# Attention and FFN on eight cores: groups of projections placed between attention steps by a new rule, another order at the beginning, and an end without memory traffic

### What does this kernel compute?

```python
# x: 16 x 2048 x 1024 float32; heads = 16, head size 64
def attention(x):
    keys = x @ triu(Wk).T; queries = x @ tril(Wq).T; values = x @ Wv.T
    # split into 16 heads of 64
    dot = einsum('bqhs,bkhs->bhqk', queries, keys) / sqrt(64)
    out = einsum('bhqk,bkhs->bqhs', softmax(dot), values)
    return out.reshape(b, t, e) @ Wu.T + bu

def ffn(x):        # weight 1024 x 1024, disha 64 x 1024
    pooled = x.reshape(b, t, 16, 64).sum(axis=-2)
    return einsum('bsd,od->bso', x, weight) + pooled @ disha

x = x + layernorm(attention(layernorm(x)))
x = x + layernorm(ffn(layernorm(x)))
```

### What was edited?

The timetable lays groups one after the other: a group starts two steps or more after the last step of the group before the previous one, takes a length of at least one step, and the rate of the rest is found by bisection so that a stretch is filled. The transposes A and L enter the same sequence when they are due; before, they were inserted afterwards in whole. Stretches begin a little later (14 instead of 13 steps into a window) and gaps are shorter. VectorE's statistics of one tile are two items of the timetable instead of one. At the beginning, tiles 8 to 15 are transposed one after each projection group, and the first exponentials come later. At the end, the attention output of tiles 30 and 31 is copied from psF into wvb0 in place of the way through memory; their second layer norms are transposed into psS0, emptied by ScalarE into tiles of their own, and the FFN goes to psS1 and psS0, from which VectorE reads its statistics and its last sum.

```diff
@@ -54,6 +54,14 @@
         self.head = [[] for _ in range(4)]
         self.tail = []
         self.done = {}
+        self.ends = [-9, -9]
+        self.due = []
+        for n in range(NG // 8 - 1):
+            if n % 2 or 8 * n >= NGL:
+                self.due.append((8 * n + 10, [("A", n)]))
+        for tc in range(NTC):
+            self.due.append((self.ln_step(tc) + 12, [("L", tc, 0), ("L", tc, 1)]))
+        self.due.sort()
         for c in range(4):
             self.head[c] = [("K", 0, 0, c)]
...
@@ -64,11 +72,9 @@
         for b in range(NB):
             for w in range(NW):
                 self.window(b, w)
-        self.insert()
         n0 = NIT - 2
         self.tail = [("A", NG // 8 - 1), ("Y", n0, 0), ("Y", n0, 1), ("Y", n0 + 1, 0),
-                     ("Y", n0 + 1, 1), ("X", n0, 0), ("X", n0, 1), ("F", n0, 0), ("F", n0, 1),
-                     ("X", n0 + 1, 0), ("X", n0 + 1, 1), ("F", n0 + 1, 0), ("F", n0 + 1, 1)]
+                     ("Y", n0 + 1, 1)]
         for g in self.tail:
             self.enter(g)
         self.services()
...
-        return {"V": 0.5, "X": 0.25}.get(g[0], 1.0)
-
-    def spread(self, groups, s0, s1):
-        total = sum(self.parts(g) * self.weight(g) for g in groups)
-        c = 0.0
-        for g in groups:
-            if g[0] == "gap":
-                c += g[1]
-                continue
-            n, run = self.parts(g), {}
-            for i in range(n):
-                s = s0 + int(c / total * (s1 - s0))
-                run.setdefault(s, []).append(i)
-                c += self.weight(g)
+        return {"V": 0.5, "X": 0.28, "L": 0.28, "A": 0.28}.get(g[0], 1.0)
...
+    def lay(self, groups, s0, s1):
+
+
+
+        def attempt(rate):
+            t, ends, due, out = float(s0), list(self.ends), list(self.due), []
+            todo = list(groups)
+            while todo or (due and due[0][0] < s1):
+                if due and due[0][0] <= t:
+                    now = due.pop(0)[1]
+                elif todo:
+                    now = [todo.pop(0)]
+                else:
+                    t = max(t, due[0][0])
+                    continue
+                for g in now:
+                    if g[0] == "gap":
+                        t += g[1]
+                        continue
+                    t = max(t, ends[-2] + 2)
+                    n = self.parts(g)
+                    took = max(n * self.weight(g) / rate, 1.0)
+                    run = {}
+                    for i in range(n):
+                        run.setdefault(int(t + i * took / n), []).append(i)
+                    out.append((g, run))
+                    t += took
+                    ends = [ends[-1], max(run)]
+            return t, ends, due, out
+
+        lo, hi = 0.5, 40.0
+        for _ in range(30):
+            mid = (lo + hi) / 2
+            if attempt(mid)[0] > s1:
+                lo = mid
+            else:
+                hi = mid
+        _, self.ends, self.due, out = attempt(hi)
+        for g, run in out:
+            self.enter(g)
             for s, i in run.items():
                 self.fill[s].append((g, i[0], i[-1] + 1))
-
-    def insert(self):
-        due = {}
-        for n in range(NG // 8 - 1):
-            if n % 2 or 8 * n >= NGL:
-                due.setdefault(8 * n + 10, []).append(("A", n))
-        for tc in range(NTC):
-            due.setdefault(self.ln_step(tc) + 12, []).extend([("L", tc, 0), ("L", tc, 1)])
-        late, inside = [], False
-        for s in range(NG):
-            late += due.get(s, [])
-            row = []
-            for g, lo, hi in self.fill[s]:
-                if not inside:
-                    row += [(a, 0, self.parts(a)) for a in late]
-                    late = []
-                row.append((g, lo, hi))
-                inside = hi < self.parts(g)
-            if not inside:
-                row += [(a, 0, self.parts(a)) for a in late]
-                late = []
-            self.fill[s] = row
-            for g, lo, hi in row:
-                if lo == 0:
-                    self.enter(g)
-                if hi == self.parts(g):
-                    self.done[g] = s
+            self.done[g] = max(run)
...
                     g += [("V", b, p, 4 * (fc % 2) + i) for i in range(4)]
                 if wi:
                     g += late[fc]
-                if g:
-                    lead = 5 if wi == 0 and fc == 0 else 0
-                    self.spread(g, s0 + fc * NST + lead, s0 + (fc + 1) * NST - 1)
+                lead = 5 if wi == 0 and fc == 0 else 0
+                self.lay(g, s0 + fc * NST + lead, s0 + (fc + 1) * NST - 1)
         elif w < 3:
             q = [("Q", b, w + 1, fc) for fc in range(NFC)]
-            self.spread([q[0], q[1], q[2]], s0, s0 + 12)
-            self.spread([*y[0], *y[1], q[3], *x[0], q[4], *f[0], *y[2], *x[1], q[5], *f[1], *y[3],
-                         *x[2], q[6], *f[2], *x[3], q[7], *f[3]], s0 + 13, s0 + 127)
+            self.lay([q[0], q[1], q[2]], s0, s0 + 12)
+            self.lay([*y[0], *y[1], q[3], *x[0], q[4], *f[0], *y[2], *x[1], q[5], *f[1], *y[3],
+                      *x[2], q[6], *f[2], *x[3], q[7], *f[3]], s0 + 14, s0 + 127)
...
                 chain.extend([("Ya", g[1])] if g[2] == 0 else
-                             [("Yb", g[1]), ("Yc", g[1]), ("Yd", g[1]), ("Ye", g[1])])
+                             [(i, g[1]) for i in ("Yb", "Yc", "Yd", "Ye", "Yf")])
...
+        for n in (NIT - 2, NIT - 1):
+            self.dve[-1].extend([("Ta", n), ("Tb", n)])
+            self.pool[-1].append(("rs", "Ta", n))
+            self.sp[-1].append(("out", n))
...
                 _, n, half = g
-                if lo == 0:
+                src, q0 = aot[n % 2], 0
+                if n >= NIT - 2:
+                    src, q0 = wvb[0], (n % 2) * D
+                    if lo == 0:
+                        e.wait_ge(f_ev, tt.at[("A", NG // 8 - 1)] + 1)
+                elif lo == 0:
                     e.wait_ge(ld_ao[n % 2], 16 * (n // 2 + 1))
                     e.wait_ge(ld_wu, 128)
                 for i in range(lo, hi):
-                    m = e.matmul(ps[:, :], aot[n % 2][:, i * 128:(i + 1) * 128],
...
@@ -641,14 +661,15 @@
 
         for tc in range(8):
             turn(tc)
-        for c in range(4):
+        for c in range(2):
+            for i, g in enumerate(tt.head[c]):
+                group(g, 0, tt.parts(g))
+                turn(8 + 4 * c + i)
+            s_step(2 * c)
+            s_step(2 * c + 1)
+        for c in (2, 3):
             for g in tt.head[c]:
                 group(g, 0, tt.parts(g))
-            if c < 2:
-                s_step(2 * c)
-                s_step(2 * c + 1)
-                for tc in range(8 + 4 * c, 12 + 4 * c):
-                    turn(tc)
         e.wait_ge(tr_ev, 2 * NTC)
         for s in range(NG):
             if 2 <= s < NG - 2:
...
+        for k in range(2):
+            n = NIT - 2 + k
+            e.wait_ge(ln2_b, n + 1)
+            if k:
+                e.wait_ge(t_xe, 1)
+            for dc in range(NDC):
+                m = e.matmul(psS[0][:, dc * 128:(dc + 1) * 128], lnb[2][:, dc * 128:(dc + 1) * 128],
+                             idn[:], start=(dc % 4 == 0), stop=True, skip_group_check=True)
+            m.then_inc(t_x, 1)
+            e.wait_ge(t_xe, k + 1)
+            for i in range(NDC):
+                for half in range(2):
+                    m = e.matmul(psS[1 - k][:, half * 512:(half + 1) * 512],
+                                 last[k][:, i * 128:(i + 1) * 128],
+                                 wft[:, i * D + half * 512:i * D + (half + 1) * 512],
+                                 start=(i == 0), stop=(i == NDC - 1))
+            m.then_inc(t_f, 1)
 
 
     def act_program(e):
...
@@ -691,11 +729,16 @@
         for tc in range(NTC):
             if tc + 1 < NTC:
                 normalise(tc + 1)
-            if tc in (8, 9, 12, 13):
-                exp((tc - 8) // 4 * 2 + tc % 2)
+            if tc in (12, 13):
+                exp(tc - 12)
             turned(tc)
+        exp(2)
+        exp(3)
         for s in range(4, NG):
             exp(s)
+        for k in range(2):
+            e.wait_ge(t_x, k + 1)
+            e.activation(last[k][:], psS[0][:, :], AF.Copy).then_inc(t_xe, 1)
 
 
...
@@ -740,9 +783,16 @@
             elif g[0] == "A":
                 k = a_order.index(g[1])
                 w = 128 * tt.parts(g)
-                if k >= 2:
-                    e.wait_ge(st_ob[k % 2], 16 * (k // 2))
-                op = e.tensor_copy(obt[k % 2][:, 0:w], ps[:, 0:w])
+                u, sub, _ = tt.step(8 * g[1])
+                if 8 * g[1] >= NGL and sub:
+                    fc = u % NFC
+                    op = e.tensor_copy(wvb[0][:].rearrange("p (t c) -> p t c", t=2)
+                                       [:, :, fc * 128:(fc + 1) * 128],
+                                       ps[:, 0:w].rearrange("p (t c) -> p t c", t=2))
+                else:
```

(120 more changed lines are left out.)

### Where does the old version spend its time?

How to read it: one execution, slowest core, us unless ns; L and a number is a source line. 1 busy time by engine, 2 the same in 40 slices (tenths; PEclk the granted TensorE clock), 3 DMA queues, 4 the chain that set the end, 5 groups by cost and what they waited for, 6 DMA issues and landing times.

```text
span 1493.3 us, 42492 instructions; the slowest of 8 cores (1485.8 to 1493.3 us)
## 1 busy us (share of the span) xinstructions
PE 1282.7 (86%) x15680; PEld 654.6 (44%) x15680; DVE 768.9 (51%) x1555; ACT 1042.0 (70%) x1073; POOL 121.9 (8%) x237
## 2 busy tenths in 40 slices
PE   3589999898999898899998998899999998888843
PEld 1355555443444344444554455444444444443311
DVE  3423343466656666565444554545545554556644
ACT  4346668986888688787654555699889888786700
POOL 2111100010011000000000000000000000000000
PEclk9789999999999899899999999999999999999976
DMA  7434532422242223522221111031213212021110
GB/s 207 93 36 58 76 52 39 100 67 72 81 125 65 86 73 96 127 66 57 67 51 34 46 19 34 25 83 41 58 40 79 48 45 81 21 69 45 61 49 28
DMA packets 89875, 97.16 MB, mean 65 GB/s; under 512 B 55632, under 2 KB 70992, under 8 KB 89680
## 3 DMA queue, kind: packets, MB, share of 16 engines
q1 hardware_dynamic: 77008, 76.63, 17.4%
q0 software_dynamic: 12672, 17.83, 9.1%
HBM read 82.90 MB, written 29.36 MB: 75 GB/s over the span
## 4 chain that ended last, share of the span: by engine, by line
PE 70%; DVE 12%; issue 8%; ACT 5%; DMA 3%; POOL 1%; DVEq 1%; ACTq 0%; POOLq 0%; SPq 0%
PE psO L532 19%; PE psS L503 17%; PE psF L584 8%; PE psF L620 7%; PE psF L611 7%; ACT pt L687 5%; PE psF L561 4%; PE psF L572 4%; DVE yt L764 1%; PE psF L603 1%; DVE ft L770 1%; DVE lnx L752 1%; DVE kfm L725 1%; DVE ff L917 1%; DMA yt<-x 1%
## 5 line engine op out<-in xcount | busy, mean ns | idle before, releaser
L687 ACT ACTIVATE pt<-psS 128x1024 bf16<-128x1024 f32 x1024 | 1006.4, 1027 | 338.1 <-PE psS L506 312.9
L532 PE MATMUL psO<-vp,pt 128*128 128x65 bf16 x8192 | 441.0, 197 | 1.0 <-issue 0.5
L503 PE MATMUL psS<-qf,kfm 64*128 64x256 bf16 x2048 | 403.7, 278 | 12.0 <-ACT pt L687 11.1
L532 PEld LDWEIGHTS psO<-vp,pt 128*128 128x128 bf16 x8192 | 315.6, 99 | 223.0 <-issue 222.5
L506 PE MATMUL psS<-qf,kfm 64*128 64x256 bf16 x2048 | 405.2, 279 | 1.0 <-issue 1.0
L503 PEld LDWEIGHTS psS<-qf,kfm 64*128 64x128 bf16 x2048 | 115.4, 94 | 313.6 <-issue 303.7
L620 PE MATMUL psF<-wft,lnx 128*128 128x512 bf16 x512 | 167.3, 400 | 24.4 <-DVE lnx L752 17.9
L611 PE MATMUL psF<-wut,aot 128*128 128x512 bf16 x512 | 165.0, 393 | 25.7 <-DMA aot<-o_b 12.8
L584 PE MATMUL psF<-wvb,lnxt 128*128 128x256 bf16 x1024 | 132.3, 275 | 3.4 <-DVE kfm L725 1.7
L506 PEld LDWEIGHTS psS<-qf,kfm 64*128 64x128 bf16 x2048 | 114.0, 94 | 1.5 <-issue 1.3
L572 PE MATMUL psF<-lnxt,wqb 128*128 128x512 bf16 x288 | 93.3, 389 | 18.8 <-DVE lnx L752 9.3
(11 more groups left out here) (65 smaller groups left out, 863.2 us busy)
## 6 DMA issues: line engine op xcount, KB each, us to landing
xt<-x SPq DMA_DIRECT2D x60, 512.0 KB, 3.8
out<-xt SPq DMA_DIRECT2D x32, 512.0 KB, 2.7
aot<-o_b SPq DMA_DIRECT2D x32, 256.0 KB, 4.0
o_b<-obt SPq DMA_DIRECT2D x56, 128.0 KB, 1.8
wvb<-wv POOLq DMA_DIRECT2D x8, 512.0 KB, 7.1
ln_b<-lnt SPq DMA_DIRECT2D x16, 256.0 KB, 2.2
lnxt<-ln_b SPq DMA_DIRECT2D x16, 256.0 KB, 5.0
yt<-x SPq DMA_DIRECT2D x4, 512.0 KB, 8.5
```

The source lines that it names most:

```text
L503: e.matmul(ps[:, i * 256:(i + 1) * 256], kfm[0:64, k0:k0 + 128], qf[0:64, q0:q0 + 256], start=(i == 0), stop=True, tile_position=(0, 0), s ...
L532: m = e.matmul(ps[:, c0:c0 + 65], p[:, h * 512 + i * 256 + qb * 128: h * 512 + i * 256 + (qb + 1) * 128], vp[:, v0:v0 + 65], start=(kc == ...
L687: e.activation(pt[s % 4][:, :], psS[s % 2][:, :], AF.Exp, scale=SCALE).then_inc(p_exp, 1)
```

### What were the times without the change?

| What | Value |
|---|---|
| time, three runs | 1491.6, 1501.33, 1535.23 us; median 1501.33 us |
| time of the profiled execution | 1494.9 us |
| its span, slowest core (core 2) | 1493.3 us |
| TensorE busy (matmul) | 1282.7 us, 86% |
| ScalarE busy | 1042.0 us, 70% |
| VectorE busy | 768.9 us, 51% |
| 0 to 100 us: TensorE, ScalarE, VectorE busy | 52.1, 43.5, 38.3 us |
| 115 to 1400 us: TensorE, ScalarE, VectorE busy | 1171.3, 973.6, 680.5 us |
| 115 to 1400 us: granted TensorE clock | 0.97 |
| 1440 to 1494 us: TensorE, VectorE busy | 22.5, 27.1 us |

### What was predicted before the run?

TensorE was taken as the bound between attention steps, idling mostly for VectorE to empty psF tiles. From 1501 us, 35 (middle), 18 (end) and 10 (beginning) were subtracted, giving 1438 us, range 1410 to 1475 us.

### Faster or slower?

Faster: a run takes 6.1% less time than it did.

The changed kernel took 1404.9 us (median of 4, 1402.2 to 1453.1) against 1497.5 us (median of 4, 1491.6 to 1535.2) before; the ratio of the two is 0.939, 95% interval 0.9352 to 0.9428, so about 92 us less. Ratios, and all times from here on, leave out executions in which the cores of one die ran at a visibly lower granted clock; without them the two kernels stand at 1404.0 us and 1495.5 us in the mean.

A forecast was written before the change was run, and what follows sets the result against it.

The forecast's parts named there:

- The beginning: Start: half of the sixteen tiles turned between projection groups, cutting 37.6 us of TensorE idle before transposes; 10 us gain.
- What bounds the middle: Between attention steps TensorE is the bound, busy 1171.3 of 1285.0 us, idle mostly waiting for VectorE to empty psF tiles.
- some 35 us of the 114 us that TensorE is idle there: Between attention steps: spaced psF groups and shorter statistics pieces remove 35 us; the rest stays as VectorE and exponential waits.
- ScalarE's place: Between attention steps: a 1.03 us softmax step is shorter than a step's matmuls, so ScalarE's idle is mostly its own waiting.
- The end: Last tiles: memory trip goes, 6.7 us, and tile 31's FFN starts another 12 us earlier; in all 18 us.
- The way to the other side: Unit borders: forced spacing delays K or Q groups, scores wait, about 50 us, giving 1523 us; slower chance 0.03.

### Why was the prediction wrong?

It forecast 1438 us in 1410 to 1475 and "faster"; the direction was right and the time, 1404.9 us, lay below the range. Of the 33 us, 25 are the stretch between the fifth and the last exponential, called the middle here, which gained 60 us instead of 35; 5 are the end. The beginning gained 4 us less than forecast. Some 6 us more are the start of the sum: it set out from 1501 us, while the kernel before takes 1495 us where the changed one takes 1404 us.

**What bounds the middle: right in kind.** The main cause of the gain is the distance between groups that share a psF tile. TensorE runs its matmuls in the program's order, so a group placed in or right after the step in which the tile's last group ended holds up the scores behind it until VectorE has emptied the tile; in one such step the next scores came 5.7 us after the last. Of 459 groups 184 stood so close before, none after, and TensorE's waits for VectorE between the fifth and the last exponential fell from 98.5 to 42.3 us on a core with a full record. The new placement put alone into the kernel before shortened this stretch from 1323 to 1263 us, all of the 60 us it gained in the full change; taking only the distance of two steps and the least group length out of the changed kernel lengthened it to 1319 us. A distance of one step instead of two, with still no more than three steps in which two groups end, cost 20 us; thirty steps with two ends but the distance kept cost nothing. So it is the distance to the same tile, not the number of ends in a step.

**The step that failed: "some 35 us of the 114 us that TensorE is idle there".** It measured 60 us as the mean of the cores. The forecast let two thirds of the waits survive as waits for queued VectorE work and for exponentials; the count shows that more than half of those for VectorE went (56 of 98.5 us). New waits gave a little back: 2.9 us more for exponentials, and 8.8 us more for the attention output on its way through memory. Idle time in all fell by 46.5 us. And the forecast counted idle time only, but TensorE's busy time for the same matmuls fell as well, by 16.9 us on that core. Part of this is the clock. Before the change, the 5.7 us step around 490 us was followed by a drop, seen in two stretches of core 2 of the kernel before, one ahead of the stall and one behind it (the column after the five busy times is the granted clock):

```profile
484.00:487.60 3.60, 3.60 (x47) 1.52 (x46) 3.37 (x5) 3.44 (x4) 0.00 (x0) 1.00 0.44 105
492.40:495.60 3.20, 3.15 (x30) 1.69 (x31) 1.32 (x2) 1.37 (x2) 0.00 (x0) 0.51 0.34 123
```

2.4 GHz before it, 1.2 GHz behind it; a score matmul that took 0.28 us took 0.39 to 0.42 us there. Spells at the lower level in the middle summed to 63 us before and 50 us after (mean of the cores), and to 61 and 48 us on the core with the 16.9 us. At half the clock, 13.6 us less of such spells are worth at most about 7 us of matmul time; this is an estimate from these rows, and where the rest of the 16.9 us comes from stays open. The Trainium skill, "TensorE: Matmul & The Clock Gate", section "Wait — 56ns, not 53.3ns?", gives 426.7 ns and 215.7 ns from start to start of matmuls with 512 columns at the two levels. By that the trace agrees: in the last output projections after the change the weight loads follow each other at 0.43 us and, once the clock has risen, at 0.22 us, and a step with two FFN matmuls takes 1.11 us against 0.89 us with one.

**ScalarE's place: right, but for the steps with nothing between.** The prediction held that an exponential of 1.03 us is shorter than the matmuls of a step. A row of an exponential lasts 1.02 us, but the rows overlap: where only scores and values stand in a step, steps follow each other at about 0.91 us (on core 3 after the change the scores at 939.26 and 940.17 us), and TensorE waits 0.16 us of each for ScalarE; with one FFN matmul between it is 0.89 us, with two 1.11 us. So ScalarE is the slower one only in the emptiest steps, and all waits for exponentials together were 11.5 us before and 14.4 us after.

**What the placement cost: a wait that the prediction did not have.** It shows in where the gain fell, by window of 128 steps, mean of the cores (window 0 from its fifth step):

| Window | 0 | 1 | 2 | 3 | 4 | 5 | 6 | 7 |
|---|---|---|---|---|---|---|---|---|
| before, us | 176.8 | 154.2 | 154.8 | 160.9 | 232.3 | 137.9 | 138.2 | 167.2 |
| after, us | 171.6 | 142.6 | 144.8 | 153.4 | 221.5 | 137.8 | 138.6 | 151.8 |

The gain came in windows 1 to 3, the ones with L groups, in windows 0 and 4, the ones with short K groups, and in window 7, which has two A groups to a unit. Windows 5 and 6 gained nothing, though 14 groups in each had begun too close to the last user of their psF tile, and their waits for VectorE fell from 7.0 to 2.2 us and from 7.2 to 2.6 us (mean of the six cores with a full record in each kernel). In return TensorE waited 3.9 and 4.8 us there for the attention output, which it had not done before, and behind that wait the clock fell: spells at 1.2 GHz went from none to 6.8 and 6.3 us. ScalarE was not the limit: TensorE waited about 1 us for exponentials in each of these windows. Window 6 on core 3, before:

```profile
1112.10:1250.30 138.20, 129.21 (x1769) 62.84 (x1767) 73.67 (x150) 123.87 (x129) 9.89 (x18) 1.00 0.23 55
```

After:

```profile
1062.50:1199.80 137.30, 130.05 (x1770) 62.24 (x1767) 73.87 (x150) 124.36 (x129) 9.93 (x18) 0.98 0.22 56
```

On core 3 the wait stands in exactly the four windows in which the new placement moved the transposes A of the attention output from the third step to the sixth (1, 2, 5 and 6); in the windows where A kept its third step there is none. That A placed earlier would take it away was not tried.

**The end: right, a little small.** Forecast 18 us, measured 23.1. Taking tile 31's FFN off VectorE's order gave 11.5 us against 12 forecast; the way to the first output projection of the last tiles became 9.9 us shorter, not only by the 6.7 us of the two transfers. The chain before also led through the store of a finished tile, 2.62 us ahead of those transfers, and that row is gone from it as well.

**The beginning: the mechanism was mostly wrong, and that 6.2 us came of it is in part luck.** Forecast were 10 us from less waiting before transposes. That waiting fell by only 3.0 us (46.8 to 43.8 us, mean of the cores). Another 1.7 us are waits for VectorE to empty psF between projection groups, which are gone, and 1.7 us are matmuls that ran faster (busy 46.2 to 44.5 us; on core 3 the granted clock rose from 0.86 to 0.90). The waits before transposes mostly moved. VectorE's order is now statistics of a tile, then emptying a projection group, then statistics of the next tile, so ScalarE waits for each next tile's statistics in turn. These are ScalarE's waits for them on core 2, before (30 to 90 us):

```profile
ACT lnb L670 <- POOL fa L973: 27.9, 2, 15.2
ACT lnx L670 <- POOL fa L973: 4.1, 1, 4.1
```

After (30 to 88 us):

```profile
ACT lnx L708 <- POOL fa L1045: 15.5, 3, 5.5
ACT lnb L708 <- POOL fa L1045: 11.4, 3, 5.9
```

Three waits of up to 15.2 us became six of up to 5.9 us, in all 32.0 us before and 26.9 us after.

**The way to the other side did not happen.** The fear was that the forced distance pushes a K or Q group past the step that needs it, and scores wait. No such wait appears in core 3's list after the change; its only row for scores is the one for exponentials, 14.4 us. What the new sequence did push too near to its use was the transposes A.

### What carries over to other kernels?

Where an in-order engine fills gaps with groups that share two buffers, count in the schedule how many groups begin before the other engine can have emptied their buffer; each such start cost about 0.25 to 0.3 us here on average, and two steps of distance removed most of it. Estimate the gain from the full list of waits for that engine, and add the slower clock that follows long stalls. Then look at what the new order delays: a transfer that used to be hidden (here the attention output's way through memory) can become the last wait of a stage and eat the stage's gain, as in windows 5 and 6. Alternating two kinds of work at the beginning brings little while a third engine still handles both in one order.

### What was unexpected?

- The changed kernel with the old placement had a middle of 1305 us against 1323 us in the kernel before, with VectorE's statistics in shorter pieces as the main difference there, though core 3's waits for VectorE fell only from 98.5 to 89.8 us. In the mean of the cores these waits fell by 7.5 us, and the spells at the lower clock from 63 to 44 us; at half the clock 19 us of spells are worth at most about 10 us (an estimate from these two sums), so the two together would account for the 17 us. It was not tried by itself.
- With the distance and the least length left out, the new sequence was slower than the old placement in the same kernel (middle 1319 against 1305 us), although it has fewer steps in which two groups end (58 against 86), as many groups that begin in or right after the step in which their psF tile's last group ended (182 against 184), and 9 us less of waits for VectorE (82 against 91 us, mean of the cores). It has the late transposes A of the attention output (the sixth step of windows 1, 2, 5 and 6 instead of the third): waits for the attention output were 12.6 us against 0.7 us, and spells at the lower clock 68 us against 44 us. It lost most in windows 5 and 6, which took 144 and 146 us against 138 and 139 us. That the late A groups are the whole of it was not tried.
